# A gated recurrence on eight cores: two candidate products on high halves alone, and inputs laid out piece by piece

## The chip, the cores and the metric

One Trainium2 chip, eight cores, one launch. Every core runs the same program on its own part of the sequence. The metric is the device time in microseconds (us) of the slowest core.

## The reference

A GRU-like recurrence over x of shape (2, 2048, 512), with a state h of 512 numbers per sequence, and every fourth step a further dense layer:

```python
def step(h, inp):
    x_t, prop = inp
    comb = jnp.concatenate([x_t, h], axis=-1)
    z = jax.nn.sigmoid(comb @ Wz + bz)
    r = jax.nn.sigmoid(comb @ Wr + br)
    comb2 = jnp.concatenate([x_t, r * h], axis=-1)
    h_cand = jnp.tanh(comb2 @ Wh + bh)
    h_new = (1.0 - z) * h + z * h_cand
    h_next = jnp.where(prop, jnp.tanh(h_new @ Wp + bp), h_new)
    return (h_next, h_new)          # prop: (t + 1) % 4 == 0 and t < T - 1
# output: x + all h_new
```

## The kernel before, in words

The 2048 steps of a sequence are not run one after another. Each core holds 65 short stretches ("own" columns) of 8 output steps each and starts every one of them 24 steps early from a guessed state, so that the guess has died out when the output begins. Beside them run 64 "past" columns, a coarser recurrence over the time before the core's share; they serve a test at the end that the states meet at the seams. So the program has 32 steps, numbered n = 0 to 31 (the first with a state is 3), and in each of them all columns move at once: a product with one 512x512 weight block is 16 matmuls of 128x128 weights on 65 (own) or 64 (past) columns.

**Halves.** Matmuls run in float16. A float32 weight or state is split into a high half and a low half. An own product "in full" is three groups of 16: weights high and low on the high state (32, alternating), then weights high on the low state (16). On high halves alone it is 16. The input part of the own sums is computed in full once at the beginning, 24 units of 12 matmuls on 272 columns (lines 1045, 1048, 1051), into `x_sums`.

**Order of a step.** It is written out by hand, per engine, with semaphores between. TensorE in a plain step n: own gate R, past candidate of n-1, own gate Z, past fill R (past inputs, `past_x`), own candidate, past fill Z, past gate R, past fill C, past gate Z. Ahead of a step n that 4 divides comes the pass (`own_pass`, `past_pass`, bank `spare`). The own chain through a step is: `h_hi` (VectorE) - gate R (TensorE) - `r_gate` (ScalarE) - `rh_hi` (VectorE, function `reset`) - candidate (TensorE, `own_candidate`) - `cand` (ScalarE) - `taken`, `h_hi` (VectorE). The past products are there to fill TensorE while that chain is elsewhere. ScalarE also copies the seeds (bias and input sums) into the PSUM banks, line 492 for own and line 461 for past.

**What turns on when.** `FULL_FROM = 15`: from step 15 on the own candidate and the own pass are in full, the past seeds come from ScalarE and `past_keep` moves from GpSimd to VectorE. `GATES_FULL_FROM = 19`: the own gates are in full. In `reset`, a full candidate costs two more VectorE operations, `rh` (line 694) and `rh_lo` (line 697).

**Loading.** SyncE issues on one queue, in this order: three pieces of the first weight block (256, 256 and 512 KB) with the two halves of `x_own` (544 KB each) behind the first and the second of them, then weight blocks 1 to 6 (1024 KB each, `ring`, five slots). GpSimd's queue brings `past_x` in four pieces, each after a weight block. In the host's arrays a partition's whole weights are one run: a weight piece's 128 rows (2048, 4096 or 8192 bytes) stand 57,344 bytes apart, those of `x_own` (4352 bytes) 8704 bytes apart, those of `past_x` (6912 bytes) 27,648 bytes apart.

```python
FULL_FROM, GATES_FULL_FROM = 15, 19
...
sp.dma_start(staged(0)[:, some], w_in[:, 0, some]).then_inc(w_first_loaded[j], 16)
...
pe.wait_ge(rh_hi_ready, nth(n))
own_product(own_sums[C], H_BLOCK + C, rh_hi, rh_lo, n >= FULL_FROM, rh_lo_ready, n - FULL_FROM + 1).then_inc(own_summed[C], 1)
```

Of the kernel before, what the change touches and what calls it, by code (L numbers as in the profile page):

```python
# [23 lines left out]
P = 128  # L24
BATCH, TIME, DIM = 2, 2048, 512
CORES = 8
KT = DIM // P
# [17 lines left out]
FULL_FROM, GATES_FULL_FROM = 15, 19  # L45
# [58 lines left out]
H_BLOCK = 3  # L104
# [24 lines left out]
def gru_kernel(nc, x_own_in, x_past_in, x_seq_in, w_in, vecs_in, marks_in, out):  # L129
    ctx = ExitStack()  # L130
    with ctx:
# [227 lines left out]
        def _(sp):  # L359

            for j, some in enumerate((slice(0, 1), slice(1, 2), slice(2, KT))):
                sp.dma_start(staged(0)[:, some], w_in[:, 0, some]).then_inc(w_first_loaded[j], 16)
                if j < OWN_PARTS:
                    sp.dma_start(x_own[:, j], x_own_in[:, j]).then_inc(x_own_loaded[j], 16)
            for b in range(1, W_BLOCKS):
                if b >= SLOTS:

                    sp.wait_ge(w_hi_ready, highs_to(b - SLOTS))
                    sp.wait_ge(w_lo_ready, lows_to(b - SLOTS))
                sp.dma_start(staged(b), w_in[:, b]).then_inc(w_loaded[b - 1], 16)  # L370
                if b == 1:
                    sp.dma_start(marks[:], marks_in).then_inc(marks_loaded, 16)
# [9 lines left out]
            with sp.If(again_sp > 0):  # L382
                sp.dma_start(w_full, w_in).then_inc(s_loaded, 16)
                sp.dma_start(x_seq, x_seq_in).then_inc(s_loaded, 16)

                sp.wait_ge(s_done, 1)
                for q in range(OWN_LEN // PROP):
                    sp.dma_start(out[q], y[:, q * PROP:(q + 1) * PROP]).then_inc(s_stored, 16)
                sp.wait_ge(s_stored, 16 * (OWN_LEN // PROP))

        @block.gpsimd
        def _(pool):
            for n in range(PAST_PARTS):
                pool.wait_ge(w_loaded[PAST_AFTER[n] - 1], 16)
                some = slice(n * PAST_FOLD, (n + 1) * PAST_FOLD)
                pool.dma_start(past_x[:, some], x_past_in[:, some]).then_inc(past_loaded[n], 16)
# [231 lines left out]
        def _(dve):  # L628
# [58 lines left out]
            def reset(n):  # L687
# [5 lines left out]
                if n >= FULL_FROM:  # L693
                    nc.vector.tensor_tensor(rh[:], r_gate[:], h[:], ALU.mult).then_inc(rh_ready, 1)
                    dve.wait_ge(rh_hi_ready, nth(n))
                    dve.wait_ge(rh_ready, n - FULL_FROM + 1)
# [233 lines left out]
        def _(pe):  # L930
# [31 lines left out]
            def own_candidate(n):  # L962
                if n == FULL_FROM:
# [4 lines left out]
                own_product(own_sums[C], H_BLOCK + C, rh_hi, rh_lo, n >= FULL_FROM, rh_lo_ready, n - FULL_FROM + 1).then_inc(own_summed[C], 1)  # L968
# [248 lines left out]
```

## Time and profile before

| what | value |
|---|---|
| median of 3 runs | 235.07 us (234.73 to 235.78) |
| the profiled execution: its time | 234.29 us |
| its span, first to last instruction, slowest core (core 0) | 232.4 us |
| spans of the eight cores | 228.1 to 232.4 us |
| TensorE busy on core 0 | 216.6 us, 93% of the span |
| ScalarE, VectorE, GpSimd busy | 71%, 68%, 15% |
| own full candidate steps | 15 to 31, 17 of them |

Busy time of TensorE is that of a pipeline: matmuls overlap, so two groups can each show a duration that is longer than the distance between their starts. The distance between starts is what counts. An idle time in brackets stands ahead of the instruction that waited, with the work that released it.

### The profile page before, as it was taken

How to read it: one execution, taken by the hardware profiler on the slowest of the kernel's cores; microseconds unless marked ns; L12 is line 12 of the kernel's file. 1: busy time of each engine (PE TensorE's matmuls, PEld its weight loads, DVE VectorE, ACT ScalarE, POOL GpSimd, SP SyncE). 2: the span in 40 equal slices, each digit the busy share in tenths (PEclk: the TensorE clock that was granted, in tenths of full speed). 3: DMA queues.
4: the chain of work that ended last, by engine and by line, in shares of the span. 5: the costliest groups of instructions: out<-in, count | busy, mean ns of one | idle time of the engine just before them, and what ended most of it. 6: DMA issues, size and time to landing. Idle time of an engine off the chain costs nothing.

```text
span 232.4 us, 13456 instructions; the slowest of 8 cores (228.1 to 232.4 us)
## 1 busy us (share of the span) xinstructions
PE 216.6 (93%) x6027; PEld 205.3 (88%) x6027; DVE 159.2 (68%) x406; ACT 165.6 (71%) x415; POOL 35.2 (15%) x51
## 2 busy tenths in 40 slices
PE   2499999999999999999999999999999999899994
PEld 0378888899989999999999999999999999899994
DVE  0556798657777876866566655977567886647676
ACT  3276485488869778876776769877689677796742
POOL 0010001013322233220000000000063331132120
PEclk9999999999999999999999999999999999999999
DMA  6999969500000000000000000000000000200020
GB/s 126 281 348 291 298 204 139 87 7 3 6 3 3 6 4 6 4 6 3 3 6 3 7 3 3 6 3 7 3 6 6 4 6 4 94 6 3 3 74 27
DMA packets 2937, 12.20 MB, mean 52 GB/s; under 512 B 576, under 2 KB 704, under 8 KB 2112
## 3 DMA queue, kind: packets, MB, share of 16 engines
q1 hardware_dynamic: 2160, 9.56, 12.9%
q0 software_dynamic: 576, 1.77, 5.0%
q8 instruction: 48, 0.79, 1.4%
q14 instruction: 9, 0.07, 0.1%
q10 hardware_dynamic: 144, 0.01, 0.0%
HBM read 12.04 MB, written 1.06 MB: 56 GB/s over the span
## 4 chain that ended last, share of the span: by engine, by line
PE 85%; ACT 5%; DVE 4%; DMA 3%; issue 2%; SPq 0%; DVEq 0%
PE own_bank L933 35%; PE past_bank L933 28%; PE spare L933 6%; PE own_bank L1045 5%; PE own_bank L1051 5%; PE own_bank L1048 5%; DMA x_own<-x_own_in 3%; DVE h_hi L716 1%; ACT cand L447 1%; DVE taken L708 1%; ACT own_bank L492 1%; DVE checks L880 1%; ACT r_gate L447 1%; DVE rh_hi L692 1%; ACT past_bank L461 1%
## 5 line engine op out<-in xcount | busy, mean ns | idle before, releaser
L933 PE MATMUL own_bank<-h_hi,w_store 128*128 128x65 f16 x1312 | 48.8, 193 | 1.4 <-DVE h_hi L745 0.2
L933 PE MATMUL past_bank<-past_x,w_store 128*128 128x64 f16 (+1 forms) x1248 | 49.5, 194 | 0.2
L933 PEld LDWEIGHTS own_bank<-h_hi,w_store 128*128 128x128 f16 x1312 | 43.6, 97 | 2.5 <-issue 2.3
L933 PEld LDWEIGHTS past_bank<-past_x,w_store 128*128 128x128 f16 x1248 | 42.4, 98 | 0.7 <-issue 0.5
L933 PE MATMUL past_bank<-past_h,w_store 128*128 128x64 f16 x896 | 35.0, 194 | 0.9 <-issue 0.4
L492 ACT ACTIVATE own_bank<-x_sums 128x260 f32<-128x260 f32 x84 | 32.5, 392 | 3.0 <-DVE x_sums L644 0.9
L933 PEld LDWEIGHTS past_bank<-past_h,w_store 128*128 128x128 f16 x896 | 30.1, 98 | 1.4 <-issue 1.4
L933 PE MATMUL own_bank<-rh_hi,w_store 128*128 128x65 f16 x720 | 26.8, 193 | 1.3 <-issue 0.5
L933 PEld LDWEIGHTS own_bank<-rh_hi,w_store 128*128 128x128 f16 x720 | 23.9, 97 | 1.9 <-issue 1.8
L708 DVE SCALAR_TENSOR_TENSOR taken<-cand,z_gate 128x260 f32<-128x260 f32 x28 | 12.0, 428 | 16.8 <-ACT cand L447 16.8
L1045 PE MATMUL own_bank<-x_parts,w_store 128*128 128x272 f16 x96 | 16.2, 295 | 6.3 <-DVE x_parts L670 6.3
L461 ACT ACTIVATE past_bank<-past_bias_seed 128x256 f32<-128x256 f32 x53 | 20.5, 387 | 1.7
L692 DVE TENSOR_TENSOR rh_hi<-r_gate,hist 128x260 f16<-128x260 f32 x21 | 10.1, 482 | 12.6 <-ACT r_gate L447 12.0
L933 PE MATMUL past_bank<-past_rh,w_store 128*128 128x64 f16 x448 | 17.9, 194 | 0.0
L1045 PEld LDWEIGHTS own_bank<-x_parts,w_store 128*128 128x128 f16 x96 | 9.7, 103 | 9.0 <-issue 6.7
L933 PE MATMUL own_bank<-h_lo,w_store 128*128 128x65 f16 x416 | 17.0, 193 | 0.1
L1051 PE MATMUL own_bank<-x_parts,w_store 128*128 128x272 f16 x96 | 16.0, 292 | 0.0
L1048 PE MATMUL own_bank<-x_parts,w_store 128*128 128x272 f16 x96 | 16.0, 292 | 0.0
L447 ACT ACTIVATE r_gate<-own_bank 128x260 f32<-128x260 f32 x28 | 10.7, 380 | 6.7 <-PE own_bank L933 6.3
L933 PEld LDWEIGHTS past_bank<-past_rh,w_store 128*128 128x128 f16 x448 | 15.2, 98 | 0.1
L634 DVE SCALAR_TENSOR_TENSOR w_store<-ring,w_store 128x1024 f16<-128x1024 f32 x12 | 14.2, 1221 | 1.5 <-ACT w_store L436 1.5
L447 ACT ACTIVATE cand<-own_bank 128x260 f32<-128x260 f32 x28 | 10.7, 381 | 6.0 <-PE own_bank L933 5.4
(109 smaller groups left out, 365.2 us busy)
## 6 DMA issues: line engine op xcount, KB each, us to landing
ring<-w_in SPq DMA_DIRECT2D x6, 1024.0 KB, 15.0
past_x<-x_past_in POOLq DMA_DIRECT2D x4, 432.0 KB, 8.5
x_own<-x_own_in SPq DMA_DIRECT2D x2, 544.0 KB, 8.2
out<-y SPq DMA_DIRECT2D x1, 520.0 KB, 2.8
ring<-w_in SPq DMA_DIRECT2D x2, 256.0 KB, 5.8
ring<-w_in SPq DMA_DIRECT2D x1, 512.0 KB, 10.9
out<-y SPq DMA_DIRECT2D x1, 390.0 KB, 2.5
out<-y SPq DMA_DIRECT2D x1, 130.0 KB, 1.9
```

The costliest lines, as they stand in the source:

```text
L447: nc.scalar.activation(dst[:], own_sums[g], func, scale=1.0 / SUM_SCALE).then_inc(own_done[g], 1)
L461: nc.scalar.activation(*past_seed(n + 1, g), ACT.Copy).then_inc(past_seeded[g], 1)
L492: nc.scalar.activation(own_sums[g], x_sums[:, g, phase, :, first:first + OWN], ACT.Copy).then_inc(seeded[g], 1)
L634: nc.vector.scalar_tensor_tensor(w_lo[:, b, some], staged(b)[:, some], W_SCALE, w_hi[:, b, some], ALU.mult, ALU.subtract).then_inc(w_lo_re ...
L692: nc.vector.tensor_tensor(rh_hi, r_gate[:], h[:], ALU.mult).then_inc(rh_hi_ready, 1)
L708: nc.vector.scalar_tensor_tensor(taken[:], cand[:], X_SCALE, z_gate[:], ALU.mult, ALU.mult).then_inc(taken_ready, 1)
L716: nc.vector.tensor_tensor(h_hi, taken[:], kept[:], ALU.subtract).then_inc(h_hi_ready, 1)
L880: nc.vector.scalar_tensor_tensor(inside, state, scale, limits[:], ALU.mult, within, accum_out=n_passed[:, i:i + 1]).then_inc(passed_ready, 1)
L933: return nc.tensor.matmul(dst, weights, v, start=False, stop=True, skip_group_check=True)
L1045: nc.tensor.matmul(x_banks[u % 3], w_hi[:, g, m, k], x_hi[:, part, k], start=k == 0, stop=False, skip_group_check=True)
L1048: nc.tensor.matmul(x_banks[u % 3], w_lo[:, g, m, k], x_hi[:, part, k], start=False, stop=False, skip_group_check=True)
L1051: last = nc.tensor.matmul(x_banks[u % 3], w_hi[:, g, m, k], x_lo[:, part, k], start=False, stop=k == KT - 1, skip_group_check=True)
```

## The change

Two edits. First, the own candidate gets its own threshold, `CAND_FULL_FROM = 17`: in steps 15 and 16 the candidate's product uses the high halves of the state and the weights alone, so the low parts of these two products are left out; the pass and everything else that hangs on `FULL_FROM` stays at 15. Second, the host lays the inputs out so that each piece that one DMA moves is one block without holes in memory: the first weight block comes as three tensors of their own, the other blocks, the halves of `x_own` and the quarters of `past_x` each lie in one run. The DMAs, their order, their sizes and the places they are written to stay.

```diff
-FULL_FROM, GATES_FULL_FROM = 15, 19
+FULL_FROM, CAND_FULL_FROM, GATES_FULL_FROM = 15, 17, 19
...
-                sp.dma_start(staged(0)[:, some], w_in[:, 0, some]).then_inc(w_first_loaded[j], 16)
+                sp.dma_start(staged(0)[:, some], w_first_in[j]).then_inc(w_first_loaded[j], 16)
                 if j < OWN_PARTS:
-                    sp.dma_start(x_own[:, j], x_own_in[:, j]).then_inc(x_own_loaded[j], 16)
+                    sp.dma_start(x_own[:, j], x_own_in[j]).then_inc(x_own_loaded[j], 16)
...
-                sp.dma_start(staged(b), w_in[:, b]).then_inc(w_loaded[b - 1], 16)
+                sp.dma_start(staged(b), w_in[b]).then_inc(w_loaded[b - 1], 16)
...
-                pool.dma_start(past_x[:, some], x_past_in[:, some]).then_inc(past_loaded[n], 16)
+                pool.dma_start(past_x[:, some], x_past_in[n]).then_inc(past_loaded[n], 16)
...
                 nc.vector.tensor_tensor(rh_hi, r_gate[:], h[:], ALU.mult).then_inc(rh_hi_ready, 1)
-                if n >= FULL_FROM:
+                if n >= CAND_FULL_FROM:
                     nc.vector.tensor_tensor(rh[:], r_gate[:], h[:], ALU.mult).then_inc(rh_ready, 1)
...
-                if n == FULL_FROM:
+                if n == CAND_FULL_FROM:
                     pe.wait_ge(w_lo_ready, lows_to(H_BLOCK + C))
...
-                own_product(own_sums[C], H_BLOCK + C, rh_hi, rh_lo, n >= FULL_FROM, rh_lo_ready, n - FULL_FROM + 1).then_inc(own_summed[C], 1)
+                own_product(own_sums[C], H_BLOCK + C, rh_hi, rh_lo, n >= CAND_FULL_FROM, rh_lo_ready, n - CAND_FULL_FROM + 1).then_inc(own_summed[C], 1)
...
-    w = np.ascontiguousarray(np.stack(weights).reshape(W_BLOCKS, KT, P, KT, P).transpose(2, 0, 3, 1, 4))
+    w = np.ascontiguousarray(np.stack(weights).reshape(W_BLOCKS, KT, P, KT, P).transpose(0, 2, 3, 1, 4))
+    first_columns = (slice(0, 1), slice(1, 2), slice(2, KT))
```

On TensorE, the own candidate of step 15 (bank `own_bank`, states `rh_hi` and `rh_lo`), between the past fills of R and Z:

```order
 L933 MATMUL past_bank<-past_x,w_store 128x64 [waits past_seeded0,past_loaded2]
 L933 MATMUL past_bank<-past_x,w_store 128x64 x15
-L933 MATMUL own_bank<-rh_hi,w_store 128x65 [waits seeded2,rh_hi_ready,w_hi_ready,w_lo_ready]
-L933 MATMUL own_bank<-rh_hi,w_store 128x65 x31
-L933 MATMUL own_bank<-rh_lo,w_store 128x65 [waits rh_lo_ready]
-L933 MATMUL own_bank<-rh_lo,w_store 128x65 x15
+L933 MATMUL own_bank<-rh_hi,w_store 128x65 [waits rh_hi_ready,seeded2,w_hi_ready]
+L933 MATMUL own_bank<-rh_hi,w_store 128x65 x15
 L933 MATMUL past_bank<-past_x,w_store 128x64 [waits past_seeded1,past_loaded2]
 L933 MATMUL past_bank<-past_x,w_store 128x64 x15
```

Of 48 matmuls 16 are left, and nothing takes another place. On TensorE, the same in step 16, which comes behind a pass (bank `spare`):

```order
 L933 MATMUL past_bank<-past_x,w_store 128x64 x16
 L933 MATMUL spare<-past_h,w_store 128x64 x16
-L933 MATMUL own_bank<-rh_hi,w_store 128x65 x32
-L933 MATMUL own_bank<-rh_lo,w_store 128x65 x16
+L933 MATMUL own_bank<-rh_hi,w_store 128x65 x16
 L933 MATMUL past_bank<-past_x,w_store 128x64 x16
 L933 MATMUL past_bank<-past_h,w_store 128x64 x32
```

Again 32 matmuls fewer, with the same neighbours. On VectorE, behind `rh_hi` of step 15 (the state of the past columns, `past_h`, is made next):

```order
 L769 TENSOR_TENSOR past_rh<-past_r,past_h 128x256 [waits past_h_ready,past_done0]
 L692 TENSOR_TENSOR rh_hi<-r_gate,hist0 128x4x65 [waits own_done0,h_ready]
-L694 TENSOR_TENSOR rh<-r_gate,hist0 128x260
-L697 TENSOR_TENSOR rh_lo<-rh,rh_hi 128x4x65 [waits rh_ready,rh_hi_ready]
 L790 TENSOR_TENSOR past_taken<-past_cand,past_z 128x256 [waits past_done2]
 L796 TENSOR_TENSOR past_h<-past_taken,past_kept 128x256 [waits past_taken_ready,past_kept_ready]
```

Two operations fall away, in step 16 the same two. ScalarE's and GpSimd's rows are the same in both kernels; SyncE's differ only in the names of the sources.

## Rows read from the trace of the kernel before

**Rows 1.** Page, part 4: the chain that ended last, shares of the span.
```profile
PE 85%; ACT 5%; DVE 4%; DMA 3%; issue 2%; SPq 0%; DVEq 0%
```

**Rows 2.** TensorE in order of time, core 0, steps 15 to 17: start us, us, instructions.
```profile
102.53 1.25 PE L933 MATMUL own_bank<-rh_hi,w_store 128*128 128x65 f16 x32
...
104.29 0.64 PE L933 MATMUL past_bank<-past_x,w_store 128*128 128x64 f16 x16
...
106.03 1.13 PE L933 MATMUL spare<-h_hi,w_store 128*128 128x65 f16 x32 [0.15 <-DVE h_hi L716]
...
110.81 1.14 PE L933 MATMUL own_bank<-rh_hi,w_store 128*128 128x65 f16 x32
...
112.27 0.64 PE L933 MATMUL past_bank<-past_x,w_store 128*128 128x64 f16 x16
...
114.00 0.65 PE L933 MATMUL own_bank<-h_hi,w_store 128*128 128x65 f16 x16 [0.15 <-DVE h_hi L716]
...
116.53 1.13 PE L933 MATMUL own_bank<-rh_hi,w_store 128*128 128x65 f16 x32 [0.45 <-DVE rh_hi L692]
```

**Rows 3.** ScalarE in order of time, core 0: step 11, then steps 15 to 17.
```profile
83.03 0.40 ACT L492 ACTIVATE own_bank<-x_sums 128x260 f32<-128x260 f32 x1
83.36 0.37 ACT L447 ACTIVATE cand<-own_bank 128x260 f32<-128x260 f32 x1
...
103.33 0.39 ACT L492 ACTIVATE own_bank<-x_sums 128x260 f32<-128x260 f32 x1
104.49 0.39 ACT L447 ACTIVATE cand<-own_bank 128x260 f32<-128x260 f32 x1 [0.77 <-PE own_bank L933]
...
111.01 0.38 ACT L478 ACTIVATE past_h<-spare 128x256 f16<-128x256 f32 x1 [0.30 <-PE spare L933]
112.47 0.39 ACT L447 ACTIVATE cand<-own_bank 128x260 f32<-128x260 f32 x1 [1.07 <-PE own_bank L933]
...
115.48 0.37 ACT L447 ACTIVATE r_gate<-own_bank 128x260 f32<-128x260 f32 x1
```

**Rows 4.** TensorE in order of time, core 0: the pass behind step 11.
```profile
84.88 0.65 PE L933 MATMUL spare<-h_hi,w_store 128*128 128x65 f16 x16 [0.37 <-DVE h_hi L716]
```

**Rows 5.** VectorE in order of time, core 0, step 15.
```profile
102.30 0.90 DVE L694 TENSOR_TENSOR rh<-r_gate,hist 128x260 f32<-128x260 f32 x1
103.30 0.43 DVE L697 TENSOR_TENSOR rh_lo<-rh,rh_hi 128x260 f16<-128x260 f32 x1
```

**Rows 6.** Chains that ended last, cores 0, 3 and 7 in turn: first input.
```profile
1.16 7.00 DMA x_own<-x_own_in
...
1.16 5.24 DMA x_own<-x_own_in
...
1.16 7.49 DMA x_own<-x_own_in
```

**Rows 7.** Stages, core 0: length, PE, PEld, DVE, ACT, POOL, clock, DMA share, GB/s.
```profile
2.00:4.00 2.00, 0.49 (x3) 0.00 (x0) 0.00 (x0) 0.64 (x2) 0.00 (x0) 1.00 1.09 220
4.00:6.00 2.00, 0.00 (x0) 0.00 (x0) 0.00 (x0) 0.63 (x1) 0.00 (x0) 1.00 0.73 159
...
12.00:14.00 2.00, 2.00 (x11) 1.28 (x10) 1.45 (x2) 1.33 (x4) 0.00 (x0) 1.00 0.99 371
```

**Rows 8.** TensorE, cores 0 and 3 in turn: first product, first own gate.
```profile
8.78 1.06 PE L1045 MATMUL own_bank<-x_parts,w_store 128*128 128x272 f16 x4 [6.29 <-DVE x_parts L670]
...
46.91 1.14 PE L933 MATMUL own_bank<-h_hi,w_store 128*128 128x65 f16 x32
...
7.02 1.07 PE L1045 MATMUL own_bank<-x_parts,w_store 128*128 128x272 f16 x4 [4.53 <-DVE x_parts L670]
...
44.33 1.14 PE L933 MATMUL own_bank<-h_hi,w_store 128*128 128x65 f16 x32
```

**Rows 9.** GpSimd's queue, core 0: its third wait for a weight block, the last.
```profile
35.02 1.06 POOL L396 DMA_DIRECT2D past_x<-x_past_in x2 [1.89 <-DMA ring<-w_in]
```

**Rows 10.** Stage 20 to 24 us of core 1, columns as in rows 7.
```profile
20.00:24.00 4.00, 3.06 (x27) 2.36 (x25) 3.96 (x9) 2.23 (x3) 0.00 (x0) 1.00 1.01 285
```

More of the change, by code:

```diff
@@ L126, with gru_kernel @@
 COUNTS = 5
-def gru_kernel(nc, x_own_in, x_past_in, x_seq_in, w_in, vecs_in, marks_in, out):
+def gru_kernel(nc, x_own_in, x_past_in, x_seq_in, w_in, w_first_in, vecs_in, marks_in, out):
     ctx = ExitStack()
@@ L382, in _ @@
             with sp.If(again_sp > 0):
-                sp.dma_start(w_full, w_in).then_inc(s_loaded, 16)
+                sp.dma_start(w_full, w_in.rearrange("b p m k n -> p b m k n")).then_inc(s_loaded, 16)
                 sp.dma_start(x_seq, x_seq_in).then_inc(s_loaded, 16)
@@ L692, in reset @@
                 nc.vector.tensor_tensor(rh_hi, r_gate[:], h[:], ALU.mult).then_inc(rh_hi_ready, 1)
-                if n >= FULL_FROM:
+                if n >= CAND_FULL_FROM:
                     nc.vector.tensor_tensor(rh[:], r_gate[:], h[:], ALU.mult).then_inc(rh_ready, 1)
                     dve.wait_ge(rh_hi_ready, nth(n))
-                    dve.wait_ge(rh_ready, n - FULL_FROM + 1)
+                    dve.wait_ge(rh_ready, n - CAND_FULL_FROM + 1)
                     nc.vector.tensor_tensor(rh_lo, rh[:], rh_hi, ALU.subtract).then_inc(rh_lo_ready, 1)
@@ L1191 @@
         given.append({
-            "x_own_in": np.ascontiguousarray(own.reshape(P, OWN_PARTS, OWN_FOLD, KT, OWN_BLOCKS).transpose(0, 1, 3, 2, 4)),
-            "x_past_in": past,
+            "x_own_in": np.ascontiguousarray(own.reshape(P, OWN_PARTS, OWN_FOLD, KT, OWN_BLOCKS).transpose(1, 0, 3, 2, 4)),
+            "x_past_in": np.ascontiguousarray(past.reshape(P, PAST_PARTS, PAST_FOLD, KT, PAST_ROW).transpose(1, 0, 2, 3, 4)),
             "x_seq_in": np.ascontiguousarray(seq.reshape(LONG, KT, P).transpose(2, 1, 0)),
             "w_in": w,
+            **{f"w_first_in{j}": np.ascontiguousarray(w[0][:, some]) for j, some in enumerate(first_columns)},
             "vecs_in": columns_of(np.stack(biases + [h0[batch]])),
@@ L1201, in dram @@
         return nc.dram_tensor(name, given[0][name].shape, F32, kind="ExternalInput").ap()
-    ins = [dram(name) for name in ("x_own_in", "x_past_in", "x_seq_in", "w_in", "vecs_in", "marks_in")]
+    ins = [dram(name) for name in ("x_own_in", "x_past_in", "x_seq_in", "w_in")]
+    ins += [[dram(f"w_first_in{j}") for j in range(len(first_columns))]] + [dram(name) for name in ("vecs_in", "marks_in")]
     out = nc.dram_tensor("out", (OWN_LEN // PROP, P, PROP, KT, OWN), F32, kind="ExternalOutput").ap()
```

## Prediction

> **What bounds the kernel now.** I read four views, in this order. The chain that ended last gives TensorE 85% of the span and every other engine 5% or less [rows 1]: from the first product on, what is taken off TensorE is taken off the time, where no wait comes in its place. TensorE in order of time, around the steps that the edit touches, is to show how tight that is. In steps 15 to 17 its waits are short: 0.15 us ahead of the pass, 0.15 us ahead of gate R of step 17, 0.45 us ahead of the candidate of step 17, each of them for VectorE [rows 2]. So beside TensorE's queue a second path lies close behind, the own chain through ScalarE and VectorE. ScalarE in order of time shows that chain's other side: there `cand` waits for TensorE, 0.77 us in step 15 and 1.07 us in step 16 [rows 3]. The fourth view is the start. Core 0 has its first input 7.00 us after its issue [rows 6], its first product starts at 8.78 us [rows 8], and in the stretch 4 to 6 us the core's DMA moves 159 GB/s, where it moves 371 GB/s from 12 to 14 us [rows 7].
>
> **The two candidates.** 48 matmuls of the candidate of step 16 take from 110.81 to 112.27 us, 1.46 us or 30.4 ns each [rows 2]; 32 fewer are 0.97 us of TensorE's queue in each step. What the end gets of it is set by the chain, so I follow that.
>
> Step 15. Its 16 matmuls still start at 102.53 us, since they wait for `rh_hi`, which is untouched. A group of 16 is through 0.65 us after its start (the row at 114.00 in [rows 2]), at 103.18 us. ScalarE starts its seed copy at 103.33 us, and in step 11, where the candidate was already 16 matmuls, `cand` starts 0.33 us after that copy (83.03 to 83.36 us) [rows 3]. So `cand` starts at 103.66 instead of 104.49 us: 0.83 us earlier, with ScalarE and no longer TensorE as what it waits for. From `cand` to the pass it is 1.54 us before (104.49 to 106.03 us), and 1.52 us in step 11 (83.36 to 84.88 us) [rows 2 to 4]. I take 1.54: the pass starts at 105.20 us, **0.83 us earlier**. TensorE gets through the three past groups behind the candidate by 102.53 + 64 x 0.0304 = 104.48 us, so a wait of 0.72 us stands ahead of the pass where 0.15 stood; step 11 has the same wait with 0.37 us [rows 4]. The bounds of this term: if the chain did not hold, TensorE would be earlier by its 0.97 us and the 0.15 us of wait, 1.12 us; if the pass only came as far ahead as a wait twice as long as step 11's allows, 0.97 + 0.15 - 0.74 = 0.38 us, which I think too low, since VectorE gets lighter here.
>
> Step 16. All before it is earlier by the same 0.83 us, so I go on in the old times. 16 matmuls from 110.81 us are through at 111.46 us; ScalarE is free of `past_h` at 111.39 us [rows 2, 3]. `cand` starts at 111.49 instead of 112.47 us: **0.98 us earlier**. Gate R of step 17 follows 1.53 us behind it as before (112.47 to 114.00 us), at 113.02 us; `r_gate` 3.01 us behind it (112.47 to 115.48 us), through seeds and past gates that ScalarE does without a gap; and the candidate of step 17, 4.06 us behind (112.47 to 116.53 us) [rows 2, 3]. All of that hangs on `cand`, not on TensorE's queue, so the whole 0.98 us arrives at 116.53 us. From there both kernels run the same instructions. Bounds: below, the 0.83 us of step 15; above, 0.98 + 0.15 us.
>
> The two VectorE operations that go, 0.90 and 0.43 us in step 15 [rows 5], and their two of step 16 lie beside TensorE's 48 matmuls; nothing on the path waits for them but the low products that go too. I cost them at nothing; if they had been on the path, their 1.3 us a step would be gain on top, which the wait of `cand` for TensorE excludes [rows 3]. What they free is that `past_h` of step 14 is made earlier, which the past gate R behind the shorter candidate needs: without that it would be late. The wait for the low weights moves from step 15 to 17, some 80 us after the last weight block has come [rows 9]: nothing.
>
> Sum of the candidates: 0.83 + 0.98 = **1.81 us**, between 1.2 (0.38 + 0.83) and 2.25 (1.12 + 1.13).
>
> **The layout.** No DMA is added, taken away or moved past another; sizes and destinations stay. What can change is how fast the memory gives the rows. The first product hangs one for one on the first half of `x_own`: landing at 8.16 us, product at 8.78 on core 0; 6.40 and 7.02 on core 3 [rows 6, 8]. Core 3 stands at its first own gate at 44.33 us, core 0 at 46.91 us [rows 8]. So if every core came as early as the earliest, the slowest would gain 2.58 us: the upper end of this term. The lower end is a loss: if core 0 got its input as late as core 7 does, 7.49 us after issue [rows 6], 0.49 us would go. Between them I weigh one pair of rows. From 12 to 14 us the queue moves rows that stand 57,344 bytes apart, at 371 GB/s; from 4 to 6 us it moves rows 8704 and 57,344 bytes apart, at 159 GB/s [rows 7]. The same kind of hole is fast at one time and slow at another, so holes alone don't make the slow stretch; that puts me nearer to nothing. But it is the small first pieces, spread widest for their size, that are slow, and on all the cores differently. I take a quarter of the upper end, **0.6 us**.
>
> For this choice there is a rule. The Trainium skill, page "DMA: Bandwidth & Descriptors", section "Latency and other measured facts", reports loss of rate for rows at a pitch of large powers of two (207 GB/s at 512 KiB, 103 at 4 MiB), and recommends padding or a contiguous layout. None of the pitches here is such a power of two, so by that rule the layout changes nothing; the 371 GB/s at the old pitch agrees, the 159 GB/s it leaves open.
>
> The halves of `x_own` and the later blocks: on core 0 TensorE doesn't wait for them; on core 1, which starts 1.5 us earlier, it is busy for only 3.06 of 4 us in the stretch 20 to 24 us [rows 10], waiting for weights. A start much earlier than core 3's would hence run into the weight stream, which is why I go no further than 2.58 us. The quarters of `past_x` are not needed for long after: nothing.
>
> **Sum.** 1.81 + 0.6 = 2.41 us. The profiled execution took 234.29 us, of which 232.4 us are span and 1.89 us lie around it; it becomes 230.0 us of span, 231.9 us in all. That execution is 0.78 us below the median of the runs, 235.07 us. What is compared is a median, so I take it from there: **232.7 us**.
>
> **The rivals.**
> - *The layout does nothing* (the case of the rule above). For it: the fast stretch at the old pitch. Against it: the slow stretch. Only the candidates count: 233.3 us.
> - *The layout brings every core's start to that of core 3.* For it: the cores differ by 2.25 us in this one landing (5.24 to 7.49 us). Against it: the first pieces came from the same kind of layout on core 3 too. 235.07 - 1.81 - 2.58 = 230.7 us.
> - *The chain eats the candidates' gain.* TensorE's new wait ahead of the pass is longer than worked out, for example because `past_kept` from GpSimd comes late for `past_h`, with past gate R, fill C and `past_r` behind it. At the low end of both terms and with nothing from the layout: 235.07 - 1.2 = 233.9 us.
> - *Slower: the weight stream.* Blocks without holes let all 16 DMA engines read neighbouring rows at one time; if the memory serves those worse, the stream is late. The last block lands at 35.0 us [rows 9]; the queue carries 8.45 MB until then (seven blocks and `x_own`), from about 2 us on 256 GB/s. To come out 0.5% slower the loop must start 1.81 + 1.18 = 3.0 us late, that is a mean below 235 GB/s where the stream has no slack. At the 159 GB/s of the slow stretch throughout, it would end at 55 us: 253 us in all. Against it: nothing in the trace shows a row order that is slow of itself.
>
> **How the numbers follow.** The forecast has a chance of 0.45 (layout gain 0.2 to 1.3 us, 232.0 to 233.1), the layout that does nothing 0.27, the start like core 3's 0.15, the eaten gain 0.07, the late stream 0.06. The range of 231.0 to 234.0 us holds the first two and the fourth and takes in the runs' own scatter; the start like core 3's mostly lies below it, the late stream above. A difference of 0.5%, 1.2 us, is about what a measurement of this kernel can tell from none. Under 233.9 us are the forecast, most of the second case and the third: 0.86. Within it: the eaten gain and a little of the second, 0.10. Slower: 0.04.
>
> **What would show it.** Step 15: the candidate 16 matmuls, `cand` 0.33 us behind ScalarE's seed copy and no wait for TensorE, a wait of about 0.7 us for `h_hi` ahead of the pass. Step 16: `cand` right behind `past_h`. From the candidate of step 15 to that of step 17: 12.2 us instead of 14.0 us. Layout: first product of the slowest core at about 8.2 us instead of 8.8, the stretch 4 to 6 us above 159 GB/s. I am wrong if the interval shrinks by under 1.2 us, or if the first product moves by more than 1.3 us to either side. It would be wrong by far if the states met the seams' test no longer: then the whole recurrence runs once more in order, step by step.

## The result

The changed kernel takes 233.94 us (median of 9 runs, 233.5 us at the lowest) beside 235.07 us for the kernel before on the same chip: a ratio of 0.9925, with a 95% interval from 0.9896 to 0.9955. One run of 249.91 us, in which four cores had a mean granted clock of 0.82 to 0.83, is left out of the ratio; below, such runs are left out likewise where a kernel has others. The forecast was 232.7 us in a range of 231.0 to 234.0 us; the time lies at the range's upper end, 1.24 us above the forecast.

The profiled execution took 234.23 us. The rows that answer to [rows 1], from the page of the changed kernel, with the row of the granted clock in 40 slices of the span:

```profile
span 232.4 us, 13322 instructions; the slowest of 8 cores (227.6 to 232.4 us)
PE 216.2 (93%) x5963; PEld 204.1 (88%) x5963; DVE 157.7 (68%) x402; ACT 165.3 (71%) x415; POOL 35.1 (15%) x51
PEclk9998889999999999999999999999999999999999
PE 83%; ACT 6%; DVE 4%; DMA 3%; issue 3%; SPq 0%; DVEq 0%
```

64 matmuls fewer, as it should be, and the same span, now of core 3. The clock row has a dip that the profile of the kernel before did not show: three slices, 18 to 34 us.

**Steps 15 to 17.** TensorE in order of time on core 0 of the changed kernel, answering to [rows 2]:

```profile
104.61 0.65 PE L933 MATMUL own_bank<-rh_hi,w_store 128*128 128x65 f16 x16
...
105.73 0.38 PE L933 MATMUL past_bank<-past_x,w_store 128*128 128x64 f16 x7 [0.21 <-issue]
...
106.42 0.64 PE L933 MATMUL past_bank<-past_x,w_store 128*128 128x64 f16 x16
107.25 1.13 PE L933 MATMUL spare<-h_hi,w_store 128*128 128x65 f16 x32 [0.19 <-DVE h_hi L716]
...
112.03 0.65 PE L933 MATMUL own_bank<-rh_hi,w_store 128*128 128x65 f16 x16
...
116.79 0.59 PE L933 MATMUL own_bank<-rh_hi,w_store 128*128 128x65 f16 x14 [0.45 <-DVE rh_hi L692]
```

Candidate to pass is now 2.64 us (104.61 to 107.25) and was 3.50 us; candidate of step 16 to that of step 17 is 4.76 us and was 5.72 us. So step 15 gives 0.86 us and step 16 gives 0.96 us. ScalarE of the same core shows by which way, answering to [rows 3]:

```profile
105.40 0.39 ACT L492 ACTIVATE own_bank<-x_sums 128x260 f32<-128x260 f32 x1
105.73 0.37 ACT L447 ACTIVATE cand<-own_bank 128x260 f32<-128x260 f32 x1
...
112.23 0.38 ACT L478 ACTIVATE past_h<-spare 128x256 f16<-128x256 f32 x1 [0.31 <-PE spare L933]
112.72 0.39 ACT L447 ACTIVATE cand<-own_bank 128x260 f32<-128x260 f32 x1
```

`cand` starts 0.33 us behind the seed copy in step 15 and does not wait for TensorE any more. In step 16 it follows `past_h`, but by 0.11 us: ScalarE is free at 112.61 us, the 16 matmuls are through at 112.68 us, and `cand` starts at 112.72 us, so there TensorE is still the later of the two, by 0.07 us in place of the 1.07 us of before.

**The start.** First product and first own gate of core 0 of the changed kernel, answering to [rows 8]:

```profile
8.40 1.07 PE L1045 MATMUL own_bank<-x_parts,w_store 128*128 128x272 f16 x4 [5.91 <-DVE x_parts L670]
...
49.09 1.11 PE L933 MATMUL own_bank<-h_hi,w_store 128*128 128x65 f16 x31
```

The product comes 0.38 us earlier, but the own gate 2.18 us later. The stages of that core say why, with the columns of [rows 7]:

```profile
4.00:6.00 2.00, 0.00 (x0) 0.00 (x0) 0.00 (x0) 0.52 (x1) 0.00 (x0) 1.00 0.57 150
6.00:8.00 2.00, 0.00 (x0) 0.00 (x0) 0.19 (x1) 0.19 (x1) 0.00 (x0) 1.00 1.00 309
...
20.00:22.00 2.00, 2.00 (x17) 1.54 (x16) 1.21 (x6) 1.18 (x2) 0.00 (x0) 0.81 1.08 233
```

The same stages of core 0 in the kernel before:

```profile
6.00:8.00 2.00, 0.00 (x0) 0.00 (x0) 0.00 (x0) 0.00 (x0) 0.00 (x0) 1.00 1.04 234
...
20.00:22.00 2.00, 2.00 (x20) 1.70 (x18) 1.61 (x6) 2.00 (x2) 0.00 (x0) 1.00 1.04 289
```

From 4 to 6 us the rate is no better than before (150 beside 159 GB/s); from 6 to 8 us it is (309 beside 234 GB/s). And from 20 to 22 us TensorE, busy all the time in both, gets 17 products through in place of 20, at a granted clock of 0.81 in place of 1.00. All eight cores have such a dip, at mean clocks of 0.985 to 0.990. From first product to first own gate the cores take 39.9 us on average (38.9 to 40.7) where they took 37.7 us (37.1 to 38.5): 2.1 us lost in one stage, more than the two candidates bring.

### The profile page after: what moved, and what is told of

It reads as the page before. It is cut to its first block, busy times and chain, and to the rows that moved or that the text cites. A ratio compares the mean times of both kernels' runs of the same rounds, so it can differ in the third digit from the quotient of the medians.

```text
span 232.4 us, 13322 instructions; the slowest of 8 cores (227.6 to 232.4 us)
## 1 busy us (share of the span) xinstructions
PE 216.2 (93%) x5963; PEld 204.1 (88%) x5963; DVE 157.7 (68%) x402; ACT 165.3 (71%) x415; POOL 35.1 (15%) x51
## 2 busy tenths in 40 slices
DMA packets 2936, 12.18 MB, mean 52 GB/s; under 512 B 576, under 2 KB 704, under 8 KB 2112
## 3 DMA queue, kind: packets, MB, share of 16 engines
HBM read 12.04 MB, written 1.06 MB: 56 GB/s over the span
## 4 chain that ended last, share of the span: by engine, by line
PE 83%; ACT 6%; DVE 4%; DMA 3%; issue 3%; SPq 0%; DVEq 0%
PE own_bank L933 34%; PE past_bank L933 27%; PE own_bank L1045 6%; PE spare L933 5%; PE own_bank L1048 5%; PE own_bank L1051 5%; DMA x_own<-x_own_in 3%; ACT cand L447 1%; DVE taken L708 1%; DVE h_hi L716 1%; ACT own_bank L492 1%; ACT past_bank L461 1%; DVE checks L880 1%; ACT z_gate L447 0%; ACT ring L509 0%
## 5 line engine op out<-in xcount | busy, mean ns | idle before, releaser
L933 PE MATMUL own_bank<-rh_hi,w_store 128*128 128x65 f16 x688 | 25.8, 193 | 1.2 <-DVE rh_hi L692 0.5
L933 PEld LDWEIGHTS own_bank<-rh_hi,w_store 128*128 128x128 f16 x688 | 22.9, 97 | 1.8 <-issue 1.8
L1045 PE MATMUL own_bank<-x_parts,w_store 128*128 128x272 f16 x96 | 16.9, 305 | 6.1 <-DVE x_parts L670 6.1
L692 DVE TENSOR_TENSOR rh_hi<-r_gate,hist 128x260 f16<-128x260 f32 x21 | 10.1, 481 | 12.2 <-ACT r_gate L447 11.6
L1048 PE MATMUL own_bank<-x_parts,w_store 128*128 128x272 f16 x96 | 16.8, 303 | 0.0
L1051 PE MATMUL own_bank<-x_parts,w_store 128*128 128x272 f16 x96 | 16.5, 298 | 0.0
L442 ACT ACTIVATE x_sums<-own_bank,bias_seed 128x272 f32<-128x272 f32 x12 | 5.8, 486 | 14.6 <-PE own_bank L1051 14.6
L458 ACT ACTIVATE past_z<-past_bank 128x256 f16<-128x256 f32 x29 | 11.0, 381 | 6.2 <-PE past_bank L933 4.8
L402 POOL TENSOR_TENSOR past_zh<-past_z,past_h 128x256 f16<-128x256 f16 x11 | 7.5, 677 | 51.3 <-ACT past_z L458 51.3
```

Of the source, the lines that this page charges most:

```text
L402: nc.gpsimd.tensor_tensor(past_zh[:], past_z[:], past_h[:], ALU.mult).then_inc(past_zh_ready, 1)
L442: nc.scalar.activation(kept_sums(u), x_banks[u % 3], ACT.Identity, bias=bias_seed[:, g, m:m + 1]).then_inc(x_kept[u % 3], 1)
L458: nc.scalar.activation(dst[:], past_gate_sums[g], func, scale=1.0 / W_SCALE).then_inc(past_done[g], 1)
L692: nc.vector.tensor_tensor(rh_hi, r_gate[:], h[:], ALU.mult).then_inc(rh_hi_ready, 1)
L933: return nc.tensor.matmul(dst, weights, v, start=False, stop=True, skip_group_check=True)
L1045: nc.tensor.matmul(x_banks[u % 3], w_hi[:, g, m, k], x_hi[:, part, k], start=k == 0, stop=False, skip_group_check=True)
```

## The experiments

The kernels of one group ran on one chip, together with runs of the kernel before. Where cores of a pair had a granted clock near 0.88 over the whole execution, they are some 13 us longer in either kernel; so beside the ratio I give the mean span of the cores whose clock was 0.98 or above in the timed runs ("mean core"), with its standard error. It averages over all eight cores, not the slowest, and so tells differences of a few tenths of a us.

For the profiles I cut each core's span at four rows of TensorE. The table has the means over the cores at full clock, one profiled execution each, in us; it is worked out from the starts of these rows.

| kernel | first product to first own gate | to candidate of step 15 | to candidate of step 17 | to the last matmul |
|---|---|---|---|---|
| before | 37.74 | 55.82 | 14.20 | 112.64 |
| changed, first profile | 39.88 | 55.45 | 12.30 | 112.54 |
| e1, candidates alone | 37.45 | 55.43 | 12.34 | 112.51 |
| e2, layout alone | 37.50 | 55.76 | 14.15 | 112.10 |
| e4, changed again | 37.73 | 55.36 | 12.34 | 112.97 |
| e5, candidates alone | 37.43 | 55.23 | 12.46 | 113.31 |
| e6, candidates, layout of the inputs | 37.69 | 55.42 | 12.36 | 113.66 |
| e7, candidates, layout of the weights | 37.50 | 55.57 | 12.50 | 113.10 |
| e8, changed, 64 ahead | 37.16 | 56.34 | 11.97 | 112.82 |
| e9, before, 64 ahead | 37.65 | 56.38 | 13.97 | 113.66 |
| e10, changed, 24 wide ones ahead | 36.84 | 55.54 | 12.42 | 113.58 |
| e11, changed, 64 wider ones ahead | 36.74 | 56.24 | 11.96 | 112.72 |
| e12, changed again | 37.34 | 55.80 | 12.35 | 112.93 |

### First group: the two halves of the change, and the clock

Two theories on the dip: L, the new layout feeds all cores so evenly that their clock falls; C, the chip or the execution decides it, in either kernel alike.

**e1**, the candidates alone: the kernel before with its own candidate threshold.

```
-FULL_FROM, GATES_FULL_FROM = 15, 19
+FULL_FROM, CAND_FULL_FROM, GATES_FULL_FROM = 15, 17, 19
```

> Only the candidates of steps 15 and 16 on high halves, inputs laid out as before. Theory L (the new layout is what lets the granted clock fall to 0.81 between 18 and 34 us, and that eats the candidates' gain): the granted clock stays at 1.00 in that stretch, mean clock 0.995 or more, and the kernel is 1.8 us faster than before (about 233.2 us, ratio 0.992), as fast as the changed kernel or faster. Theory C (this chip lowers the clock in that stretch whatever the kernel, and the layout is worth nothing or a little): mean clock about 0.987 here too, and again 1.8 us faster than before on the same chip. From the candidate of step 15 to that of step 17, 12.2 us in both theories.

**e2**, the layout alone: the changed kernel with the old threshold.

```
-FULL_FROM, CAND_FULL_FROM, GATES_FULL_FROM = 15, 17, 19
+FULL_FROM, CAND_FULL_FROM, GATES_FULL_FROM = 15, 15, 19
```

> Only the layout, the candidates of steps 15 and 16 in full as before. Theory L: granted clock 0.81 from about 18 to 34 us, mean 0.987, first own gate at 48 to 49 us on the slowest core, and 0.5 to 1 us slower than before (about 235.8 us, ratio 1.003). Theory C: the clock as in the kernel before on the same chip, and the same time as before or up to 0.6 us less (234.5 to 235.1 us).

**e3**, the changed kernel as it is.

> The changed kernel once more, on the chip of the two others. Theory L: slower than or equal to the candidates alone (233.9 against 233.2 us), mean clock about 0.987. Theory C: equal to the candidates alone or up to 0.6 us faster.

Measured: 245.84 us for the kernel before, 244.28 us for e1 (ratio 0.995, 0.9889 to 1.0011), 245.02 us for e2, 243.59 us for e3. On this chip nearly every execution of every kernel, the one before included, had one or more pairs of cores at a low clock. Spans and clocks of three cores of e1:

```profile
core 0: 240.5 us, clock 0.875
core 1: 241.5 us, clock 0.875
core 2: 228.7 us, clock 1.000
```

The cores at full clock tell the halves apart: 229.94 us before, e1 1.04 us below it (standard error 0.25), e2 0.60 us below (0.22), e3 1.90 us below (0.28). The two halves add up within their errors. Theory L falls as far as it says that the layout alone does it: here the kernel before and e1 have low cores too, at mean clocks near 0.88 in their timed runs, which in the trace of e1 are 0.81 from 18 to 178 us, and e2 and e3 have cores at full clock in their timed runs.

### Second group: which rows of the layout

Two theories: X, the rows of `x_own` decide the start; W, it is the weights' first pieces, above all the 2048-byte rows of the second.

**e4**, the changed kernel as it is. **e5**, e1's kernel again.

> The changed kernel a third time, for the clock and for the whole. Theory L (the new layout is what lets the granted clock fall to 0.81 in the stretch of the input products): mean clocks of the kernel before on the same chip are 0.995 or more where those of this one are below 0.99, and the difference to before is 1.1 us. Theory C (the clock falls by chip and by execution, in either kernel alike): the kernel before shows the same mean clocks as this one, and where both keep the clock, this one is 2.0 to 2.4 us faster, about 231.5 to 232.7 us.

> The candidates alone again. By the spans of the cores that kept their clock in the first call it is 1.0 to 1.5 us faster than before; by the interval from the candidate of step 15 to that of step 17 (12.2 us instead of 14.0) 1.8 us. Theory L: its clock stays where that of the kernel before is. Theory C: the same, and the changed kernel's too.

**e6**, the changed kernel with the weights in their old layout, so that only the inputs lie without holes.

```
-                sp.dma_start(staged(0)[:, some], w_first_in[j]).then_inc(w_first_loaded[j], 16)
+                sp.dma_start(staged(0)[:, some], w_in[:, 0, some]).then_inc(w_first_loaded[j], 16)
```

> Candidates as changed, and of the layout only the halves of x_own and the quarters of past_x as blocks without holes; the weights as before. Theory X (the first half of x_own decides the start, so its own rows do): first product of the slowest core at 8.1 to 8.4 us as with the whole layout, 0.6 us faster than the candidates alone. Theory W (the gain comes from the 2048-byte rows of the second weight piece, which run beside x_own from 6 to 8 us): that stretch stays at 195 to 240 GB/s, first product at 8.7 to 9.3 us, the same time as the candidates alone.

**e7**, the changed kernel with the inputs in their old layout, so that only the weights lie without holes.

```
-                    sp.dma_start(x_own[:, j], x_own_in[j]).then_inc(x_own_loaded[j], 16)
+                    sp.dma_start(x_own[:, j], x_own_in[:, j]).then_inc(x_own_loaded[j], 16)
```

> Candidates as changed, and of the layout only the weights as blocks without holes; x_own and past_x as before. Theory X: first product of the slowest core at 8.7 to 9.3 us, the same time as the candidates alone. Theory W: 280 to 330 GB/s from 6 to 8 us, first product at 8.1 to 8.4 us, 0.6 us faster than the candidates alone.

Measured: 233.44 us before, 231.28 us for e4 (ratio 0.9901, 0.9866 to 0.9937), 239.49 us for e5 over all its runs (ratio 0.9985, 0.9947 to 1.0023), 232.39 us for e6 (0.9911, 0.987 to 0.9951), 233.47 us for e7 (0.9973, 0.9946 to 1.0001). Mean core against before: e5 -0.84 us (0.17), e7 -1.06 (0.15), e6 -1.70 (0.17), e4 -1.95 (0.16). So the inputs' layout, of `x_own` and `past_x` together, is worth 0.86 us (standard error 0.20), the weights' 0.22 us, which is about its error, both 1.11 us. Theory X holds, with the rows of the two inputs not told apart. The latest first input of any core says the same: 6.22 us after its issue in e6, 7.69 us in e7, 7.49 us before [rows 6]. Core 7 of e6, from its chain that ended last:

```profile
1.16 6.22 DMA x_own<-x_own_in
```

and core 1 of e7:

```profile
1.16 7.69 DMA x_own<-x_own_in
```

The stage 20 to 22 us of core 0 of e4 has no dip:

```profile
20.00:22.00 2.00, 2.00 (x19) 1.68 (x18) 0.63 (x3) 0.76 (x2) 0.00 (x0) 1.00 1.00 237
```

On this chip the changed kernel keeps its clock as the kernel before does, and by the medians of the runs at full clock it is 2.1 us faster. That fits theory C. It is not shown for the chip of the result: there no timed run of the kernel before has its clock on record, and the dip from 18 to 34 us on all eight cores came in no other profile, so a dip that needs both that chip and the new layout is not excluded.

### Third and fourth group: where the candidates' gain goes

The candidates alone bring 0.84 and 1.04 us, not the 1.8 us that steps 15 to 17 lose in every profile of the table. Something comes back. Theory I: TensorE's instructions arrive in packets, TensorE idles at fixed places of its stream, and 64 matmuls fewer moved all that stands behind step 16 against these places. Theory P: the pace of the other engines. On the start there were H, the first products are slow because TensorE stood idle, and J, they wait for their casts anyway.

**e8**, the changed kernel with 64 matmuls of zeros ahead, while TensorE waits for its first input:

```
+            for i in range(64):
+                nc.tensor.matmul(own_banks[2][:, 0:OWN - 1], zeros[:, 0:P], zeros[:, 0:OWN - 1], start=True, stop=True, skip_group_check=True)
```

> The changed kernel with 64 more matmuls of zeros (64 columns each, into a sum's bank that the first product starts anew) right behind the five that open the banks, while TensorE waits for its first input. Two questions. First, what was given back: from the candidate of step 17 to the last instruction the cores at full clock took 112.6 us on average in the kernel before and 112.9 to 113.7 us in the kernels whose candidates of steps 15 and 16 are short. Theory I (TensorE's instructions come late at fixed places of its stream, and 64 matmuls taken out moved what stands behind step 16 against these places): the 64 put ahead restore the places, so this stretch is 112.2 to 112.7 us again. Theory P (the stretch is longer for another reason, the pace of the other engines behind the shorter steps): it stays at 113 us. Second, the start: in every profile the first five or six groups of four products take 0.91 us instead of 0.46 us. Theory H (TensorE's clock is at its lower level because it stood idle before them): from the first product to the first own gate 1.5 to 2.3 us less than the 37.1 to 38.5 us of now, and 229 to 230 us in all beside 231.3 us. Theory J (the first products wait for their casts): under 0.7 us less.

**e9**, the kernel before with the same lines.

> The kernel before with the same 64 matmuls ahead. Theory I: everything behind the start stands 64 matmuls later in the stream, so the stretch from the candidate of step 17 to the end changes from its 112.6 us, by 0.3 to 1 us, and idle times of TensorE with no releaser come at other places than 97 to 104 us and 200 to 204 us. Theory P: it stays within 0.2 us of 112.6 us, and the idle times keep their places. Theory H: the start gains 1.5 to 2.3 us here as well, 231 to 232 us beside 233.4 us; theory J: under 0.7 us.

**e10**, the changed kernel with 24 of them, of 260 columns (`range(24)`, `0:KT * OWN`).

> The changed kernel with 24 matmuls of zeros ahead, of 260 columns each, so that TensorE is busy about as long but its stream is only 24 matmuls longer. Theory I: the stretch from the candidate of step 17 to the end is not restored to 112.2 to 112.7 us other than by chance, and differs from that of the kernel with 64 ahead. Theory P: the same 113 us in both. Theory H: the start gains 1.5 to 2.3 us, as with 64 ahead. Theory J: under 0.7 us.

Measured: 233.86 us before; e8 231.44 us (ratio 0.99, 0.9866 to 0.9934), e9 235.36 us (1.0069, 1.0041 to 1.0097), e10 233.79 us (0.9991, 0.9966 to 1.0016). Mean core: e8 -2.22 us (0.17), e9 +1.44 (0.16), e10 +0.14 (0.15).

64 matmuls of zeros in a time in which TensorE does nothing make the kernel before 1.44 us slower. The table shows where: 0.56 us before step 15, and 1.02 us behind step 17 (113.66 beside 112.64 us). From 20 us to the last products the granted clock is 1.00 on all cores of both, so the clock is not the reason. The idle times with no releaser say how. In the kernel before, core 2, step 28 (idle time in square brackets):

```profile
202.25 0.61 PE L933 MATMUL own_bank<-rh_hi,w_store 128*128 128x65 f16 x15 [0.64 <-issue]
202.70 0.65 PE L933 MATMUL own_bank<-rh_lo,w_store 128*128 128x65 f16 x16
```

e8, core 2, the same step:

```profile
198.50 0.61 PE L933 MATMUL own_bank<-rh_hi,w_store 128*128 128x65 f16 x15 [0.64 <-issue]
198.95 0.65 PE L933 MATMUL own_bank<-rh_lo,w_store 128*128 128x65 f16 x16
```

Both idle ahead of the last 15 of the 32 matmuls of one candidate. The changed kernel without the 64 (e4, core 7) idles one step earlier, in a gate's low product:

```profile
188.29 0.46 PE L933 MATMUL own_bank<-h_lo,w_store 128*128 128x65 f16 x10 [0.50 <-issue]
188.59 0.80 PE L933 MATMUL own_bank<-rh_hi,w_store 128*128 128x65 f16 x21
```

and so does the kernel before with the 64 (e9, core 6):

```profile
193.12 0.46 PE L933 MATMUL own_bank<-h_lo,w_store 128*128 128x65 f16 x10 [0.51 <-issue]
193.42 0.77 PE L933 MATMUL own_bank<-rh_hi,w_store 128*128 128x65 f16 x20
```

Ahead of the same 10 of 16 matmuls, to the single one. Behind step 16 the stream of e4 stands 64 matmuls earlier than that of the kernel before, and that of e9 stands 64 later: 128 apart, and the places agree. The page of the kernel before has the queue that could make such a period:

```profile
q8 instruction: 48, 0.79, 1.4%
```

48 packets of 16 KB for 6027 matmuls and as many weight loads are 126 matmuls a packet, an estimate that takes them all as TensorE's. That is near the 128 by which the two streams stand apart. The Trainium skill, page "Runtime: NRT & Kernel Launch", section "Instruction fetch mechanics", says that instructions are refilled in blocks of 16 KiB, 256 instructions each, and that crossing one is mostly hidden. The block agrees with the 128 matmuls and their weight loads; "mostly hidden" does not, with idle times of 0.2 to 0.9 us at such places and 1.44 us for a shift by half a block in e9.

So theory I holds for the places. For the sum, the traces can be put against each other matmul by matmul: behind the candidate of step 17 all kernels run the same 3557 recorded matmuls, and the distance from each start to the next, a mean over the cores at full clock, is subtracted from that of the same matmul in the other kernel. The difference sits almost whole within two matmuls of places that stand 126 matmuls apart: one row of places for the kernels whose stream stands as that of the kernel before (before, e2, e8, e11), another, half a period on, for those that stand 64 matmuls to either side of it (changed, e1, e4 to e7, e12, and e9). At the first row the second set of kernels saves 1.2 us. At its own row it loses 1.3 to 2.6 us by the execution, 1.9 us on average without e9 and 2.6 us in e9. All other matmuls together differ by 0.3 us at most. Ahead of step 15 it is much the same: within three matmuls of their places e8, e9 and e11 lose 1.3 to 1.4 us, and they save 0.8 us at those of the rest. The idle times with no releaser do not show these sums: those above 0.15 us behind step 17 add up to 0.6 us on average in the first set and to 0.4 us in the second without e9, as a late instruction also shows as a longer distance between starts or a longer wait.

What is left of the two rows of places, 0.4 us, is the difference that the table shows too: with the places of the kernel before the last stretch takes 112.1 to 112.8 us, with the others (without e9) 112.5 to 113.7 us, on average 113.0 beside 112.6 us. It is a mean over profiles: e1 and e5, the same kernel, are 0.8 us apart. e8 came out 0.1 us above the 112.2 to 112.7 us expected, and what it gets there and at the start it in part pays ahead of step 15 (56.34 us, where e4 and e12 have 55.36 and 55.80).

e10 holds something else. Its start is 0.9 us shorter than e4's, and yet it gains nothing on the kernel before. Its stretches add up to 218.38 us, as e4's (218.40 us). But from the last matmul's start to the end of the span every core takes 4.9 to 5.5 us, in the other kernels 1.8 to 2.9 us. The last of the engines' own work on core 2 of e10, in a span of 232.1 us:

```profile
226.91 0.16 DVE L890 TENSOR_SCALAR again<-own_bank 128x1 int32<-128x1 f32 x1 [0.37 <-PE own_bank L1118]
```

What lies behind it is TensorE's branch over the part that computes the recurrence in order, a jump that every core takes. On core 2 of e10 (shortest, median and longest time in ns, then the start in us):

```profile
L1122 PEldq COMPARE_BRANCH  x1: 3978/3978/3978, 227.8 to 227.8; - x1
```

and on core 2 of e4:

```profile
L1119 PEldq COMPARE_BRANCH  x1: 504/504/504, 226.1 to 226.1; - x1
```

On the eight cores of e10 it takes 3.4 to 4.0 us, in every other kernel 0.4 to 0.9 us. While it lasts, core 2 of e10 receives a packet on the queue q8 (from 228.0 to 229.5 us):

```profile
q8 instruction: 1, 0.02, 4.3%
```

It comes 2.2 us after the last work of the other engines; in e4 the packet of that size comes behind the end of the span. The same section of the Trainium skill says that a taken branch whose target has not been fetched waits for a transfer; the trace agrees, and the price is some 3 us here. That 24 matmuls put the target on the wrong side of a packet is the reading that fits; it was not tried by moving the target.

On the start, TensorE of e8, core 4:

```profile
2.28 3.62 PE L1037 MATMUL own_bank<-zeros 128*128 128x64 f16 x64
8.66 0.62 PE L1048 MATMUL own_bank<-x_parts,w_store 128*128 128x272 f16 x4 [2.76 <-DVE x_parts L670]
9.17 1.03 PE L1051 MATMUL own_bank<-x_parts,w_store 128*128 128x272 f16 x4
9.99 1.11 PE L1054 MATMUL own_bank<-x_parts,w_store 128*128 128x272 f16 x4
```

with this granted clock, the third figure from the end, from 10 to 12 us:

```profile
10.00:12.00 2.00, 2.00 (x10) 1.22 (x9) 1.90 (x6) 0.79 (x2) 0.00 (x0) 0.50 1.10 305
```

and TensorE of e10, core 4:

```profile
2.28 4.89 PE L1037 MATMUL own_bank<-zeros 128*128 128x260 f16 x24
7.33 0.62 PE L1048 MATMUL own_bank<-x_parts,w_store 128*128 128x272 f16 x4 [0.17 <-DVE x_parts L670]
7.85 0.64 PE L1051 MATMUL own_bank<-x_parts,w_store 128*128 128x272 f16 x4
...
9.12 0.41 PE L1054 MATMUL own_bank<-x_parts,w_store 128*128 128x272 f16 x2 [0.23 <-DVE x_parts L676]
...
20.17 0.64 PE L1048 MATMUL own_bank<-x_parts,w_store 128*128 128x272 f16 x4 [0.86 <-DVE x_sums L644]
```

After an idle time of 2.76 us the groups of four soon start 0.91 us apart again (9.99 to 10.90 us for the next), which for 272 columns is the lower level of the clock, 1.2 GHz; with the zeros up to the first product they start 0.52 us apart, near the 0.46 us of the higher level, 2.4 GHz, and then TensorE waits for casts and sums instead. So H and J each have a part: beside e4 0.6 us are gained in e8 and 0.9 us in e10, where H asked for 1.5 to 2.3 us. These kernels ran on different chips, and the changed kernel's own start differs by 0.4 us between e4 and e12, so the sizes are rough. e9 gained only 0.1 us by the same lines, and its clock says part of why. Core 2 of e9:

```profile
8.00:10.00 2.00, 0.79 (x4) 0.58 (x5) 1.38 (x3) 0.66 (x1) 0.00 (x0) 0.50 1.00 309
10.00:12.00 2.00, 2.00 (x11) 1.29 (x9) 2.00 (x6) 0.63 (x1) 0.00 (x0) 0.50 0.99 310
12.00:14.00 2.00, 2.00 (x11) 1.28 (x10) 1.44 (x3) 1.81 (x4) 0.00 (x0) 0.50 1.06 328
```

Cores 2, 4 and 5 of e9 stand at 0.50 through these three stages, in e8 no core through more than one. The three take 38.3 us on average from first product to first own gate, the other five 37.3 us. Why the clock came back later on them stays open.

**e11**, e8's kernel with 128 columns in each of the 64, so that TensorE stays busy up to the first product and the places stay those of e8. **e12**, the changed kernel on the same chip.

> The changed kernel with 64 matmuls ahead again, now of 128 columns, so that TensorE stays busy until about 7.7 us (24 of 260 columns ended at 7.2 us and let the first product run at the higher level; 64 of 64 columns ended at 5.9 us and did not). Theory I: behind the start the stream stands as in the kernel with 64 narrow ones, so the idle times with no releaser come at the same places, and the stretch from the candidate of step 17 to the end is 112.3 to 113.0 us. Theory H: from the first product to the first own gate 36.2 to 37.0 us, as with 24 ahead (36.9), so 0.3 us less than with 64 narrow ones: the mean core 2.4 to 2.8 us below the kernel before, a ratio of 0.988. Theory J: the first products wait for their casts and for the matmuls ahead, no gain over the narrow ones or a loss: 0.990 to 0.993.

> The changed kernel as it is, on the same chip as the kernel with 64 wide matmuls ahead. Its clock stays at 0.995 and above or falls to 0.81 for a stretch: if to 0.81, then the kernel with 64 ahead falls as well (theory C, the chip decides). At full clock its mean core is 1.9 to 2.0 us below the kernel before, a ratio of 0.990, and the kernel with 64 ahead is 0.3 to 0.9 us below it by theory I; by theory P the two differ by the start alone, under 0.5 us.

Measured: 234.93 us before; e11 231.38 us (ratio 0.9865, 0.9834 to 0.9896), e12 232.15 us (0.989, 0.9864 to 0.9916). Mean core: e11 -2.59 us (0.20), e12 -2.17 (0.22). e11 starts as e10 does (36.74 us) and has its idle times where e8 has them (core 2: 198.51 us, ahead of the same last 15 matmuls; last stretch 112.72 us). It has the lowest ratio of all kernels that ran here; its gain over e12, 0.77 us in the median and 0.4 us (0.21) in the mean core, is about as large as what these runs can tell.

## Why the forecast came out as it did

**The candidates, step by step: right.** 0.86 us in step 15 and 0.96 us in step 16 where 0.83 and 0.98 were forecast, by the way that was forecast: `cand` 0.33 us behind the seed copy, then close behind `past_h` and, as the forecast's own sum had it, just behind the 16 matmuls. From the candidate of step 15 to that of step 17 it is 12.18 us on core 0, forecast 12.2 us, and 12.3 to 12.5 us on average in all kernels with short candidates and nothing ahead. The wait ahead of the pass shows as 0.19 us for `h_hi`; but the group ahead of it is followed 0.83 us after its start where such groups follow at 0.48 us, so 0.35 us, and 0.21 us of idle time with no releaser had used up part of the 0.7 us.

**What the end gets of it: the step that failed.** "From there both kernels run the same instructions" took for granted that the same instructions cost the same. They stand 64 matmuls earlier in TensorE's stream, and e8 and e9 show that this moves the places at which the stream is late. By the mean cores of e1 and e5 the candidates alone bring 0.84 to 1.04 us, not 1.81 us and not the 1.2 us of the lower bound. Of what is missing, 0.4 us is seen in the last stretch of the traces, 1.86 us lost at the new places less 1.23 us saved at the old ones and 0.20 us elsewhere; the other 0.4 us or so is not located, since a profile is one execution and the timed runs have no trace. The rival "the chain eats the candidates' gain" named such an end, but by another mechanism, a late `h_hi` or `past_kept`, which the rows above exclude.

**The layout: the size held, the place did not.** 0.6 us were forecast; 0.60 us (0.22) by e2 and 1.11 us (0.20) by e4 against e5 were measured, both within its bounds. The size was in part luck: it was a quarter of an upper end of 2.58 us, and that end was too high by 0.82 us, as the first products of cores 0 and 3 are only 1.76 us apart and the rest of the distance between their first own gates arises behind them, where the forecast gives no reason why the first input should decide it. The rival that it does nothing falls: the inputs' rows with holes cost 0.86 us here. With it falls what the forecast drew from the Trainium skill's page "DMA: Bandwidth & Descriptors", section "Latency and other measured facts", which reports a loss at pitches of large powers of two: that other pitches cost nothing. But the stretch 4 to 6 us stayed at 150 GB/s where more than 159 was forecast. The gain came one stage later, 6 to 8 us (309 beside 234 GB/s), while the first half of `x_own` is still under way (it lands at 7.78 us on core 0); and core 0's first product came at 8.40 us in place of 8.78 us, not at 8.2 us. The latest first product of any core came at 8.54 us, in e4 at 8.28 us and in e12 at 8.97 us, against 9.27 us before. The start like core 3's did not come, and the weight stream did not get late.

**What the forecast did not have at all: the clock.** In the comparison that gave the result the changed kernel ran its profiled and its timed executions at mean clocks of 0.98 to 0.99, which in the profile is the dip to 0.81 from 18 to 34 us and 2.1 us. On the chip of the second group, where both kernels keep their clock, the change brings 2.1 us by the medians of the runs at full clock, and on that of the fourth 2.6 us, beside the 2.37 us of the forecast. Whether the kernel before dipped in its timed runs on the chip of the result is not recorded, so how much of the 1.24 us between 232.7 and 233.94 us is the clock and how much the shifted stream stays open. Both misses make the time longer, and together they used up the room that the range kept for a layout without effect and an eaten gain. That the time still lies in the range, by 0.06 us, is luck as much as working: the full gain of steps 15 and 16 did not reach the end, and the clock was no term of the sum.

## What to carry to other kernels

An edit that takes instructions out of a fully unrolled stream moves everything behind it against the packets in which instructions arrive. In a kernel whose TensorE hardly idles that is worth about as much as the edit itself (1.44 us for 64 idle matmuls here), so compare the distances between starts in both traces, matmul by matmul, before a gain of a few tenths of a percent is put down to the edit; the idle times with no releaser point to the places, but hold only a part of the loss. Compare the granted clock of each stage before comparing stages, and time small edits on more than one chip.

## What the runs showed of the hardware

- 64 matmuls of zeros where TensorE has nothing to do cost 1.44 us in one kernel (e9); in the other, e8's mean core is as far below the kernel before (2.22 us) as that of the changed kernel itself (1.90 to 2.17 us).
- 24 matmuls more ahead made TensorE's branch at the end 3.4 to 4.0 us long (e10), where it takes 0.4 to 0.9 us in every other kernel; a packet of instructions arrived while it lasted.
- The places at which TensorE's instructions come late stand 126 recorded matmuls apart, and 64 matmuls more or fewer ahead put them half a period on. Behind step 17 they cost 1.2 us at the places of the kernel before and 1.3 to 2.6 us at the others.
